# Layer 3 of a four-layer network: roots used one step later on VectorE, four root buffers, and the squares of keys on GpSimd

**Profile.** One profiled execution on the slowest core, in us unless ns is written; L12 is line 12 of the kernel. 1 busy time (PEld: TensorE's weight loads), 2 busy tenths in 40 slices (PEclk: granted clock), 3 DMA queues, 4 the chain that ended last, 5 costly groups with the idle time before them and its releaser, 6 DMA issues. The chain is left out here.

```text
span 3543.4 us, 94028 instructions
## 1 busy us (share of the span) xinstructions
PE 3116.1 (88%) x38656; PEld 1762.0 (50%) x38656; DVE 2208.6 (62%) x5202; ACT 2054.2 (58%) x4412; POOL 1133.1 (32%) x1446
## 2 busy tenths in 40 slices
PE   6999999999937999999999759999956888888887
PEld 2333333333214566555566437777734556555554
DVE  5877877887725676767676434554544555665555
ACT  3666766766624655565655326566534666666665
POOL 3433443343212222222222012222222445544344
PEclk9999999999968999999999879999988999999998
DMA  6778787778742333322333134445432323233322
GB/s 200 156 169 174 146 183 174 169 148 173 167 126 52 78 70 84 82 82 70 85 78 77 48 118 147 150 145 161 136 119 75 89 93 104 80 92 95 101 86 87
DMA packets 286234, 413.94 MB, mean 117 GB/s; under 512 B 25953, under 2 KB 242801, under 8 KB 264817
## 3 DMA queue, kind: packets, MB, share of 16 engines
q1 hardware_dynamic: 263248, 270.32, 25.6%
q0 software_dynamic: 18432, 134.23, 19.0%
q10 hardware_dynamic: 4128, 3.39, 0.3%
HBM read 219.30 MB, written 53.81 MB: 77 GB/s over the span
## 5 line engine op out<-in xcount | busy, mean ns | idle before, releaser
L732 DVE TENSOR_TENSOR l_probs<-l_psum,l_decay 128x1024 f32<-128x1024 f32 x512 | 598.5, 1219 | 162.0 <-PE l_psum L628 151.3
L780 ACT ACTIVATE l_sizes<-l_probs 128x2048 f32<-128x2048 f32 x256 | 487.1, 1908 | 300.5 <-DVE l_probs L732 292.8
L1793 ACT ACTIVATE l_logits<-l_logits,l_low 128x100 f32<-128x100 f32 x1024 | 373.2, 366 | 320.1 <-DVE l_low L1773 318.4
L1800 POOL TENSOR_TENSOR l_logits<-l_logits,l_inv 128x400 f32<-128x400 f32 x256 | 221.2, 864 | 843.2 <-DVE l_inv L1779 839.8
L628 PE MATMUL l_psum<-l_qk 32*128 32x512 f32 x2048 | 339.0, 644 | 7.9 <-POOL l_qk L866 4.2
L881 POOL DMA_DIRECT2D l_sizes<-l_sizes x128 | 111.2, 869 | 548.0 <-ACT l_sizes L780 535.9
L1632 POOL TENSOR_TENSOR l_E<-l_E,l_causal 128x1024 f32<-128x1024 f32 x64 | 153.1, 2393 | 376.8 <-DVE l_x_act L1365 221.4
L643 PE MATMUL l_psum<-l_probs,l_V 128*32 128x512 f32 x2048 | 270.6, 600 | 1.8 <-DVE l_probs L732 1.6
L299 PE MATMUL l_psum<-l_xT,l_w_up 128*128 128x512 f32 x512 | 231.8, 607 | 13.9 <-DVE l_row_var L1423 9.8
L1785 DVE COPY l_PT<-l_psum 100x512 f32<-100x512 f32 x256 | 173.8, 679 | 104.3 <-PE l_psum L1746 104.0
L1735 PE MATMUL l_psum<-l_keys,l_q_blocks 128*64 128x100 f32 x4096 | 233.0, 255 | 3.7 <-issue 2.2
(11 more groups left out here) (246 smaller groups left out, 6089.7 us busy)
## 6 DMA issues: line engine op xcount, KB each, us to landing
l_sizes<-l_sizes POOLq DMA_DIRECT2D x128, 1024.0 KB, 7.6
l_V_windows<-v_image SPq DMA_DIRECT2D x512, 100.0 KB
l_V_windows<-v_padded SPq DMA_DIRECT2D x512, 100.0 KB
l_E<-rows_c SPq DMA_DIRECT2D x64, 512.0 KB, 6.0
l_xT<-y SPq DMA_DIRECT2D x24, 1024.0 KB, 5.2
y<-l_res SPq DMA_DIRECT2D x32, 512.0 KB, 3.7
l_e_everywhere<-rows_e SPq DMA_DIRECT2D x112, 128.0 KB, 5.7
l_xT<-x SPq DMA_DIRECT2D x8, 1024.0 KB, 11.8
```

The source lines that it names most:

```text
L732: nc.vector.tensor_tensor(probs[:, N % 2, 2 * p:2 * p + 2, :], ring.region(name).rearrange("p (a n) -> p a n", a=2), decay[:, h:h + 2, s0: ...
L780: nc.scalar.activation(sizes[:, slot(N), :, :], probs[:, N % 2, :, :], ACT.Abs).then_inc(sized, 1)
L1793: nc.scalar.activation(e, e, ACT.Exp, scale=-1.0, bias=self.low[:, N % 4, i:i + 1], accum_out=self.total[:, N % 4, i:i + 1]).then_inc(self ...
L1800: nc.gpsimd.tensor_tensor(p, p, self.inv[:, N % 4, :].unsqueeze(2).to_broadcast([P, STEP, NKEY]), ALU.mult).then_inc(self.p_ready, 1)
```

**Starting point.**

- median of 3 runs: 3555.93 us (3553.08 to 3559.39)
- profiled execution, its own time: 3545.22 us
- its span in the profile: 3543.4 us
- busy share of the span: PE 88%, DVE 62%, ACT 58%, POOL 32%
- layer 3, 2719 to 3520 us: busy in 801 us: PE 666.6, DVE 468.3, ACT 518.3, POOL 368.7 us
- granted TensorE clock, mean of the span; of layer 3: 0.945; 0.93

**Computes.**

```python
def _L3_conv_ref(x, w_qkv, w_qn, w_kn, w_wp, b_wp, w_on, w_out):
    def rms_norm(x, w):
        return x / jnp.sqrt(jnp.mean(x * x, axis=-1, keepdims=True) + EPS) * w
    qkv = jax.nn.silu(x @ w_qkv.T)
    q, k, v = jnp.split(qkv, 3, axis=-1)
    q_flat = apply_rope(rms_norm(q.reshape(B, L, H, D), w_qn))
    k_flat = apply_rope(rms_norm(k.reshape(B, L, H, D), w_kn))
...
    wp = jax.nn.silu(x @ w_wp.T + b_wp)
    width_raw, sharp_raw = jnp.split(wp, 2, axis=-1)
    width = jax.nn.sigmoid(width_raw) * max_dist + 0.5
    sharp = jax.nn.sigmoid(sharp_raw) * 9.5 + 0.5
...
    scores = jnp.einsum('blhd,blwhd->blhw', q_flat, k_win) * scale
    soft_mask = jax.nn.sigmoid((width.reshape(B, L, H, 1) - rel_dist) * sharp.reshape(B, L, H, 1))
    scores = scores - (1.0 - soft_mask) * 10000.0
    attn = jax.nn.softmax(scores, axis=-1)
    out = jnp.einsum('blhw,blwhd->blhd', attn, v_win).reshape(B, Hs, Ws, C)
    out = rms_norm(out, w_on)
    return jax.nn.silu((out + v) @ w_out.T)
...
    x = x + _L3_conv_ref(_gn(x), L3_conv_w_qkv, ...)
```

**Patch.** Seven things in layer 3: (1) VectorE multiplies by a root about a step after ScalarE made it: first-half queries in steps 13 and 14 instead of 12 and 13, keys in steps 14 (one) and 15 (three) instead of 13 and 14 (two each), second-half queries in steps 3 and 4 instead of 1 and 2; (2) the roots have four buffers instead of three; (3) the squares of the four key units are made by GpSimd as a product, with a semaphore of their own; (4) the finishes move from steps 13, 14 to step 12, and from 4, 5 to 5, 7; (5) the first squares of queries both stand in step 10; (6) the root of the output's mean stands ahead of the squares in step 11; (7) one unit of the soft mask's arguments moves from step 10 to 9.

```diff
@@ -2125,7 +2125,7 @@
 GAIN = 10000.0 / 2
 MAXD = float(np.sqrt(2.0) * (WIN // 2))
-SOFT_PLAN = {4: (5, 8), 5: (8, 11), 6: (11, 13), 7: (13, 15), 8: (15, 17), 9: (17, 19), 10: (19, 21)}
+SOFT_PLAN = {4: (5, 8), 5: (8, 11), 6: (11, 13), 7: (13, 15), 8: (15, 17), 9: (17, 20), 10: (20, 21)}
 
 
@@ -2139,7 +2139,8 @@
 MEANS_AT = {12: (0, 2), 13: (2, 4), 14: (4, 6), 15: (6, 8)}
 ROOTS_AT = {12: (0, 2), 13: (2, 4), 14: (4, 6), 15: (6, 7)}
-SQUARES_AT = {10: (0, 1), 11: (1, 3), 12: (3, 4), 13: (4, 6), 14: (6, 8)}
+SQUARES_AT = {10: (0, 2), 11: (2, 3), 12: (3, 4), 13: (4, 6), 14: (6, 8)}
+KEYS_AT = {14: (0, 1), 15: (1, 4)}
 BUSY = range(4, 11)
 
@@ -2203,7 +2204,7 @@
         tanh = L.sb("tanh", [P, 2, BANK])
         square = L.sb("square", [P, 3, BANK])
-        rec = L.sb("rec", [P, 3, BANK])
+        rec = L.sb("rec", [P, 4, BANK])
         vs = L.sb("V", [P, NT, C])
         VT = L.sb("VT", [P, 3, HALVES, BANK])
@@ -2221,7 +2222,7 @@
 
         xn_ready, t_ready, sq_ready, r_ready = L.sem("xn_ready"), L.sem("t_ready"), L.sem("sq_ready"), L.sem("r_ready")
-        k_done, q_done = L.sem("k_done"), L.sem("q_done")
+        k_done, q_done, ksq_ready = L.sem("k_done"), L.sem("q_done"), L.sem("ksq_ready")
         wp_tanh, wp_mult, wp_ready, wp_loaded, wp_used = (L.sem(n) for n in ("wp_tanh", "wp_mult", "wp_ready", "wp_loaded", "wp_used"))
         arg_ready, soft_ready = L.sem("arg_ready"), L.sem("soft_ready")
@@ -2358,7 +2359,10 @@
                 def mean(b, j):
                     name = ("mean", b, j)
-                    pe.wait_ge(sq_ready, 8 * b + j + 1)
+                    if MEANS[j][0] == "k":
+                        pe.wait_ge(ksq_ready, 4 * b + number_of(j) + 1)
+                    else:
+                        pe.wait_ge(sq_ready, 4 * b + number_of(j) + 1)
                     ring.may_fill(pe, name)
                     nc.tensor.matmul(ring.region(name), head_mean[:, :], square[:, j % 3, :], start=True,
@@ -2475,7 +2479,7 @@
                     r0 = WIN // 2 + 16 * half
                     k = keys[b % 2][:, g, :].rearrange("p (r c) -> p r c", c=IMAGE)[:, r0:r0 + 16, WIN // 2:WIN // 2 + SIDE]
-                    nc.vector.scalar_tensor_tensor(k, k, w_qk[:, 0:1], rec[:, (u + 2) % 3, :].rearrange("p (r c) -> p r c", c=SIDE),
+                    nc.vector.scalar_tensor_tensor(k, k, w_qk[:, 0:1], rec[:, (u + 2) % 4, :].rearrange("p (r c) -> p r c", c=SIDE),
                                                    ALU.mult, ALU.mult).then_inc(k_done, 1)
 
@@ -2497,7 +2501,7 @@
                         i = nc.vector.tensor_tensor(w.q[r, g, half * 32:(half + 1) * 32, a * 16:(a + 1) * 16],
                                                     sq_q[r, u, :].rearrange("p (t q) -> p t q", q=16),
-                                                    rec[r, j % 3, :].rearrange("p (t q) -> p t q", q=16), ALU.mult)
+                                                    rec[r, j % 4, :].rearrange("p (t q) -> p t q", q=16), ALU.mult)
                     i.then_inc(q_done, 1)
 
@@ -2539,19 +2543,19 @@
                         wp_silu(b + 1, 1)
                     if b + 1 < B:
-                        for j in range(*MEANS_AT.get(n, (0, 0))):
-                            if MEANS[j][0] == "k":
-                                scale_key(b + 1, number_of(j))
+                        if n in (13, 14):
+                            scale_query(b + 1, n - 13)
+                        for u in range(*KEYS_AT.get(n, (0, 0))):
+                            scale_key(b + 1, u)
+                    if n in (3, 4) and 0 < b < B:
+                        scale_query(b, 3 + n)
                     if n in BUSY and 2 <= N < B * STEPS + 2:
                         w.copy_turned(nc, dve, N - 2)
-                    if n in (4, 5) and b > 0:
-                        finish(b - 1, 1, n - 4)
-                    if n in (13, 14) and b < B:
-                        finish(b, 0, n - 13)
-                    if n in (1, 2) and 0 < b < B:
-                        scale_query(b, 5 + n)
-                    if n in (12, 13) and b + 1 < B:
-                        scale_query(b + 1, n - 12)
+                    if n in (5, 7) and b > 0:
+                        finish(b - 1, 1, n // 2 - 2)
+                    if n == 12 and b < B:
+                        finish(b, 0, 0)
+                        finish(b, 0, 1)
 
             @block.scalar
@@ -2561,7 +2565,7 @@
                         ring.is_taken(act, name)
                         if b > 0:
-                            act.wait_ge(q_done, 4 * b)
+                            act.wait_ge(k_done, 4 * b)
                             act.wait_ge(wp_loaded, 64 * b)
                         nc.scalar.activation(rec[0:2 * NH, half, :], wp_in[:, half, :], ACT.Tanh, scale=0.5).then_inc(wp_tanh, 1)
@@ -2589,13 +2593,7 @@
                     ring.is_taken(act, (MEANS[j][0], b) + MEANS[j][1:])
                     to = square[:, j % 3, :]
-                    if MEANS[j][0] == "k":
-                        u = number_of(j)
-                        r0 = WIN // 2 + 16 * (u // 2)
-                        k = keys[b % 2][:, u % 2, :].rearrange("p (r c) -> p r c", c=IMAGE)[:, r0:r0 + 16, WIN // 2:WIN // 2 + SIDE]
-                        nc.scalar.activation(to.rearrange("p (r c) -> p r c", c=SIDE), k, ACT.Square).then_inc(sq_ready, 1)
-                    else:
-                        nc.scalar.activation(to, sq_q[:, number_of(j), :], ACT.Square).then_inc(sq_ready, 1)
+                    nc.scalar.activation(to, sq_q[:, number_of(j), :], ACT.Square).then_inc(sq_ready, 1)
 
                 def root_of_mean(b, j):
@@ -2603,15 +2601,15 @@
                     if j == 0:
                         act.wait_ge(wp_loaded, 64 * (b + 1))
-                    if at >= 3:
-                        c, d = (at - 3) // 8, (at - 3) % 8
+                    if at >= 4:
+                        c, d = (at - 4) // 8, (at - 4) % 8
                         if MEANS[d][0] == "k":
                             act.wait_ge(k_done, 4 * c + number_of(d) + 1)
                         else:
                             act.wait_ge(q_done, 4 * c + number_of(d) + 1)
-                    nc.scalar.activation(rec[:, j % 3, :], ring.region(name), ACT.Ln, bias=eps4[:, :]).then_inc(ring.took(name), 1)
+                    nc.scalar.activation(rec[:, j % 4, :], ring.region(name), ACT.Ln, bias=eps4[:, :]).then_inc(ring.took(name), 1)
                     ring.is_taken(act, name)
-                    nc.scalar.activation(rec[:, j % 3, :], rec[:, j % 3, :], ACT.Exp, scale=-0.5).then_inc(r_ready, 1)
+                    nc.scalar.activation(rec[:, j % 4, :], rec[:, j % 4, :], ACT.Exp, scale=-0.5).then_inc(r_ready, 1)
 
                 def copy_values(b, half, g):
@@ -2660,7 +2658,7 @@
                 nc.scalar.preload_act_table_set("natural_log_exp_and_others")
                 for j in range(9):
-                    if j < 8:
+                    if j < 8 and MEANS[j][0] == "q":
                         squares(0, j)
                     if j > 0:
@@ -2697,12 +2695,13 @@
                             if b * STEPS + k < B * STEPS:
                                 soften(b * STEPS + k)
-                    if b + 1 < B:
-                        for j in range(*SQUARES_AT.get(n, (0, 0))):
-                            squares(b + 1, j)
                     if n == 11 and b < B:
                         nc.scalar.preload_act_table_set("natural_log_exp_and_others")
                         root_of_out(b, 0)
+                    if b + 1 < B:
+                        for j in range(*SQUARES_AT.get(n, (0, 0))):
+                            if MEANS[j][0] == "q":
+                                squares(b + 1, j)
                     if b + 1 < B:
                         for j in range(*ROOTS_AT.get(n, (0, 0))):
@@ -2729,6 +2728,17 @@
                     m.then_inc(arg_ready, 1)
 
+                def squares(b, j):
+                    at = 8 * b + j
+                    if at >= 3:
+                        ring.is_full(pool, ("mean", (at - 3) // 8, (at - 3) % 8))
+                    ring.is_taken(pool, (MEANS[j][0], b) + MEANS[j][1:])
+                    to = square[:, j % 3, :]
+                    u = number_of(j)
+                    r0 = WIN // 2 + 16 * (u // 2)
+                    k = keys[b % 2][:, u % 2, :].rearrange("p (r c) -> p r c", c=IMAGE)[:, r0:r0 + 16, WIN // 2:WIN // 2 + SIDE]
+                    nc.gpsimd.tensor_tensor(to.rearrange("p (r c) -> p r c", c=SIDE), k, k, ALU.mult).then_inc(ksq_ready, 1)
+
                 def apply(b):
                     pool.wait_ge(norm.got_root, b + 1)
@@ -2741,6 +2751,9 @@
                 for M in range(5):
                     soft_args(M)
+                for j in range(8):
+                    if MEANS[j][0] == "k":
+                        squares(0, j)
                 for N in range(B * STEPS + 1):
                     b, n = step_of(N)
```

**Effect.** Change in run time: -0.42%.

The changed kernel took 3541.19 us (median of 20 runs, 3525.35 to 3556.26) against 3556.36 us of the kernel before (20 runs, 3537.02 to 3568.38): ratio 0.9958, 95% interval 0.9943 to 0.9973. It is faster by about 15 us, where 53 us had been forecast. The profiled execution took 3538.46 us, its span is 3536.6 us.

What follows compares the result with a forecast made beforehand. No single engine but a ring of waits bounds layer 3's image change: 18 us VectorE work plus 4 makes about 22 instead of 29.8, seven times 55 us, 53 kept; predicted 3503 us, range 3480 to 3535.

Steps and rivals of the forecast that it cites:

- The ring of waits: Layer 3, image change: VectorE's products wait for roots, roots for exponentials needing the next logits, TensorE's means for roots.
- the first step of the forecast that failed: Layer 3, steps 12 to the next image's 0: 29.8 us becomes about 22, nearly 8 us less per image change.
- 18 us of VectorE's own work: Those four steps: queries, keys and finish operations together 11.5 us, logits with copy 6.4 us.
- the term of 4 us: Image change: added for TensorE turning probabilities behind the means and step 0's scores waiting for three keys, 2.25 us.
- The second step that failed: Image change: four key squares, 0.64 us each on ScalarE, go to idle GpSimd at an estimated 1.2 us each.
- The third step that failed: Query products moved from steps 1 and 2 to 3 and 4 may give back a little; 55 us lowered to 53.
- The rival: Image change: ring stays closed through GpSimd's squares and bank waits, 3.5 us added seven times, 3580 us; slower 0.06.

**Why the forecast had the way right and the size wrong.**

The main cause of the measured gain is that VectorE's products with roots were moved a step behind the making of the roots. With squares, second-half finish and second-half queries left where they were, this part (with the four buffers, the first half's finish in step 12 and the order of steps 9 to 11, which were not taken apart) took the image from 105.6 to 98.9 us and layer 3 from 899.5 to 856.2 us (program: 3523.01 against 3558.00 us, ratio 0.9891). The three other parts gave more than half of it back: with all of them, layer 3 took 879.6 us and the program 3541 against 3556 us.

**The ring of waits.** The forecast said that, at an image change, VectorE waits for roots made in the same step and so holds the next logits, which hold the exponentials ahead of the next roots. That was right. Before, VectorE's first key product of step 13 waited 2.72 us for a root, that of step 14 2.68 us, and the query product of step 12 1.35 us, all ended by ScalarE. With two shorter ones of 0.49 us these waits came to 7.7 us in that image change. In the changed kernel, and with the later products alone, no product of these steps waits for a root. What the four buffers and the first half's finish in step 12 contribute to this was not tested by themselves.

**The size of that gain.** This is the first step of the forecast that failed. It took the four intervals from step 12's reciprocal to that of step 0 from 29.8 to 22 us: 18 us of VectorE's own work and 4 us for TensorE's late turning and the keys in front of the scores. With the later products alone they came to 23.3 us: VectorE's own work was 17.1 us, and its waits, for turned probabilities and for scores, were 6.2 us on average over the seven image changes. So the term of 4 us was the one too small. The trace of the kernel before already had 4.8 us of such waits in one image change, besides those for roots:

```profile
3106.43 0.69 DVE L1785 COPY l_PT<-l_psum 100x512 f32<-100x512 f32 x1 [3.65 <-PE l_psum L1746]
...
3131.68 0.26 DVE L1773 CUSTOM_DVE_ANT_0 l_logits<-l_psum,l_soft 128x100 f32<-128x100 f32 x1 [1.16 <-issue]
```

The first is the wait for turned probabilities in step 12, the second the idle time in front of the logits of step 0, to which three keys were then added. In the changed kernel the four intervals came to 24.5 us, of which 5.4 us are such waits: 2.4 to 2.5 us in step 12, 0.9 to 2.3 us in step 15 and 1.3 to 2.1 us in front of the logits of step 0. With TensorE's means put behind its turning and weighing, the changed kernel took 3516.95 us, its image fell from 102.1 to 99.6 us, and the four intervals came to 21.9 us.

**The squares on GpSimd.** The second step that failed: the forecast booked them as free, on an engine that sits idle, at 1.2 us each by estimate. Their length was about right (1.05 us alone, 1.47 us each for the two beside the query product), but the price was put at nothing, and it lay on VectorE: the query product of step 13 beside them took 4.59 us instead of 2.77. With the squares on ScalarE again it took 2.76, and the image fell from 102.1 to 100.8 us. SBUF — State Buffer, section Who interferes with whom, of the Trainium skill states that a VectorE instruction with two SBUF inputs contends with a GpSimd instruction that reads SBUF. By that rule query product and squares exclude each other. The trace agrees that each slows the other: 1.82 us more on VectorE, and 2.94 us for two squares that take 2.10 alone. The rows do not show that they exclude each other wholly: one after another they would need 2.77 and 2.10, so 4.87 us, and both were done 4.59 us after the product's start.

**The moved finish and the moved queries.** The third step that failed. The forecast said that the queries moved from steps 1 and 2 to 3 and 4 "may give back a little" and took 2 us in all for it; the finish moved from 4, 5 to 5, 7 it did not price at all. Both lie in the stretch where TensorE projects the next image. Undoing both, with the squares already on ScalarE, took the image from 100.8 to 98.9 us. Undoing only one gave nothing (102.5 and 102.4 against 102.1 us): with the finish back, the interval to step 5 grew from 13.9 to 14.9 us under queries and finish together; with the queries back, the interval to step 5 fell from 13.9 to 8.9, but those to steps 2 and 3 grew from 6.7 to 11.7 and those to steps 8 and 9, where the late finish lands, from 15.5 to 16.7. Both single trials still had the squares on GpSimd. One mechanism in it is the collision of step 3, a query product of 3.39 us beside GpSimd's normalisation of 4.73 us (3.01 alone) for which TensorE waits 2.19 us. How the 1.9 us split between this and the late finish was not isolated and stays open.

**The end.** The forecast had no term for it. The finish in step 7 also lies behind the last image, once. There TensorE waits for it with an empty machine, as the end of the changed kernel's timeline shows:

```profile
3523.04 0.74 DVE L2489 SCALAR_TENSOR_TENSOR l_OT<-l_OT,l_w_on,l_O_rec 128x512 f32<-128x512 f32 x1
...
3523.82 0.69 DVE L2492 TENSOR_TENSOR l_OT<-l_OT,l_VT 128x512 f32<-128x512 f32 x1
...
3524.56 5.40 PE L299 MATMUL l_psum<-l_OT,l_w_out 128*128 128x512 f32 x8 [3.52 <-DVE l_OT L2492]
```

The first half's gates stand ahead of this finish on VectorE. From VectorE's last reciprocal to its last addition it went from 21.2 to 26.0 us, 4.8 us more, and with the finish back in steps 4 and 5 to 21.7.

The sum: 53 us forecast, seven image changes of 7.6. Of each, 0.9 went to the later products themselves, which gave 6.7 (the four intervals gave 1.4 us less than forecast, and the other twelve gained 0.3 where 0.3 had been given away), 1.9 to the moved finish and queries, 1.3 to the squares; seven times 4.1 and 4.8 at the end is 33.5, and 53 less 33.5 is 19.5, against 19.9 us in layer 3 of the traces. These terms come from the same traces, so that they close is bookkeeping, and the split between squares and moves holds for the order in which they were undone. The timed runs give 15 us, with an interval of about 10 to 20.

**The rival**, 3580 us because the ring stays closed, fell: the intervals to steps 13, 14 and 15 went from 27.1 to 18.0 us. Its cost in front of step 0 is real, though: that interval grew from 2.6 to 6.5 us.

**What to carry to other kernels.**

Where an in-order engine multiplies by something that another engine makes in the same step, put the product a step later and give it one more buffer; price that alone. Work moved along with it must be priced where it lands, by what runs there on the engine it shares with, and by what stands behind it in the last, otherwise empty iteration. Relieving an engine is worth something only while someone waits for it: the same squares on GpSimd gained 2.0 us per image in the old order and cost 1.3 in the new one, so such parts are to be measured again after each change of order, and together, since two moves here gave nothing when undone singly, and 1.9 us when undone as a pair (with the squares back on ScalarE).

**What the runs showed of the hardware beyond what was expected.**

A product of two SBUF operands on VectorE (four of 32x512) took 2.77 us alone, 3.07 us when it began under GpSimd's scaling, 3.39 us beside a normalisation of one tensor, and 4.59 us beside two squares. GpSimd's four normalisations took 3.01 us alone and 4.73 us beside it. GpSimd's product of 128x512 took 1.05 us alone, and two of them 2.94 us beside VectorE's.

The granted TensorE clock was higher where gaps had closed, here in the stretch 2760 to 3500 us of the kernel before, the changed one, and the one with later products alone:

```profile
2760.00:3500.00 740.00, 616.77 (x11178) 423.66 (x11166) 430.80 (x1558) 479.29 (x1472) 338.39 (x638) 0.92 0.31 93
```

```profile
2760.00:3500.00 740.00, 630.22 (x11778) 445.12 (x11776) 462.41 (x1624) 484.60 (x1502) 399.02 (x691) 0.94 0.32 97
```

```profile
2760.00:3500.00 740.00, 635.12 (x12191) 444.86 (x12195) 452.45 (x1662) 505.60 (x1563) 360.36 (x680) 0.97 0.33 98
```

Columns are the stretch and its length, busy time and instructions of PE, PEld, DVE, ACT and POOL, and the granted clock (third from the end): 0.92, 0.94 and 0.97. In the changed kernel the stretch 3225 to 3232.5 us, the end of step 15 and step 0 of one image, ran at 0.51, the lower level of 1.2 GHz, and its 16 score matmuls took 1.57 us; in step 3 of the same image, at the higher level, they took 0.88. The clock fell ahead of the wait for the keys: it was 1.00 from 3222 to 3224 us, 0.78 in the next two and 0.50 in the two after. In those first two microseconds TensorE was busy for 1.10, having waited 1.62 us for ScalarE's logarithm of a mean to free a bank:

```profile
3222.79 1.10 PE L2367 MATMUL l_psum<-l_square,l_head_mean 128*128 128x512 f32 x2 [1.62 <-ACT l_rec L2610]
```

One image earlier the clock was still 1.00 at the same place, though TensorE had been busy for only 1.03 of 2 us there, and the scores took 0.89 us. What decides between the two is not shown. The price is: the four intervals took 23.8 us there and 25.4 at the lower clock, with waits of VectorE of 0.90 and 1.30 us instead of 1.73 and 2.11.
